# One copy for the turned hidden rows, halved late expert copies, and a bank of its own for the last shared chunk

**Profiler page.** The page is one execution under the profiler, slowest core; times in us unless marked ns, Lnnn a source line. Parts: engine busy times, 40 slices in busy tenths (PEclk is TensorE's granted clock), DMA queues, the critical chain, the costliest instruction groups (busy, mean ns, idle before and its releaser), DMA issues.

```text
span 908.9 us, 17285 instructions
## 1 busy us (share of the span) xinstructions
PE 890.4 (98%) x5590; PEld 796.8 (88%) x5590; DVE 565.1 (62%) x1381; ACT 495.0 (54%) x1379; POOL 280.0 (31%) x270
## 2 busy tenths in 40 slices
PE   8999999999999999999999999999998999999997
PEld 6898989889898989898988977888887899999886
DVE  6754553645445454545455656985778877776788
ACT  3545455555445454544454556566465776766732
POOL 3140400303104012034400035367765444444400
PEclk9899999999999999999999999999999999999999
DMA  6999999601000010012000030053937444447392
GB/s 198 336 304 275 292 278 282 154 1 53 1 27 26 1 53 1 1 53 94 25 1 22 10 148 4 33 172 129 348 121 264 112 124 129 120 126 234 119 307 93
DMA packets 81278, 115.15 MB, mean 127 GB/s; under 512 B 6953, under 2 KB 69806, under 8 KB 80944
## 3 DMA queue, kind: packets, MB, share of 16 engines
q1 hardware_dynamic: 38144, 55.80, 19.5%
q10 hardware_dynamic: 36192, 41.12, 17.1%
q0 software_dynamic: 6864, 17.19, 5.2%
HBM read 54.35 MB, written 59.60 MB: 125 GB/s over the span
## 4 chain that ended last, share of the span: by engine, by line
PE 88%; DVE 6%; ACT 3%; issue 1%; DMA 1%; POOL 0%; ACTq 0%; SPq 0%; DVEq 0%
PE bank L1565 52%; PE bank L1970 7%; PE bank L1672 6%; PE bank L1651 6%; PE bank L1660 3%; PE bank L1926 3%; PE bank L1986 3%; PE bank L1990 2%; PE bank L1951 2%; DVE hid_area L1002 1%; PE bank L1977 1%; PE bank L1573 1%; PE bank L1978 1%; PE bank L1582 1%; PE bank L1833 1%
## 5 line engine op out<-in xcount | busy, mean ns | idle before, releaser
L1002 DVE TENSOR_TENSOR hid_area<-bank,hid_area 112x128 fp32r<-112x128 f32 (+3 forms) x321 | 136.3, 425 | 144.6 <-ACT hid_area L749 117.1
L1565 PE MATMUL bank<-tok_area,arena_a 128*128 128x512 f32 x762 | 204.8, 405 | 0.0
L1565 PEld LDWEIGHTS bank<-tok_area,arena_a 128*128 128x128 f32 x762 | 137.0, 190 | 24.2
L732 ACT ACTIVATE work<-bank,negm 128x128 f32<-128x128 f32 x256 | 90.5, 367 | 92.0 <-DVE negm L1064 91.9
L725 ACT ACTIVATE work<-bank,bqk_sb 128x512 f32<-128x512 f32 x128 | 88.3, 690 | 72.8 <-PE bank L1565 70.2
L446 POOL TENSOR_TENSOR arena_a<-raw,fixed 128x512 fp32r<-128x512 f32 x21 | 22.3, 1062 | 285.3 <-DMA bv_sb<-in_bv 256.0
L1565 PE MATMUL bank<-arena_a,tok_area 128*128 128x256 f32 x768 | 109.2, 293 | 0.0
L666 POOL DMA_INDIRECT ys<-y_ring,dest x79 | 79.9, 1011 | 87.9 <-ACT y_ring L909 85.3
L1970 PE MATMUL bank<-wE,hid_area 128*128 x474 | 95.7, 337 | 4.9 <-DVE hid_area L1002 4.8
L1565 PEld LDWEIGHTS bank<-arena_a,tok_area 128*128 128x128 f32 x768 | 97.6, 194 | 0.0
L1565 PE MATMUL bank<-hid_area,x_area 128*128 128x512 f32 x384 | 96.1, 399 | 0.0
(11 more groups left out here) (191 smaller groups left out, 1588.7 us busy)
## 6 DMA issues: line engine op xcount, KB each, us to landing
hs<-h_even ACTq DMA_DIRECT2D x1, 36448.0 KB, 153.6
work<-hs SPq DMA_DIRECT2D x79, 134.0 KB, 2.3
we_raw<-in_we SPq DMA_DIRECT2D x16, 608.0 KB, 7.9
y_all<-ys SPq DMA_DIRECT2D x8, 1024.0 KB, 11.6
raw<-in_wqkv SPq DMA_DIRECT2D x8, 768.0 KB, 5.0
work<-in_x SPq DMA_DIRECT2D x4, 512.0 KB, 5.6
acc<-h_even SPq DMA_DIRECT2D x1, 2048.0 KB, 19.1
raw<-in_w SPq DMA_DIRECT2D x2, 1024.0 KB, 5.9
```

What stands on the lines that cost most here:

```text
L732: last = nc.scalar.activation(probs[:, m, i], SC_BANK[m][:, i * T:i * T + T], ACT.Exp, bias=negm[:, m, i:i + 1], scale=SCALE, accum_out=rs ...
L1002: return nc.vector.tensor_tensor(target, whole, high.bitcast(f32), ALU.subtract)
L1565: last = nc.tensor.matmul(out_ap, stationary(s), moving(m), start=start and i == 0, stop=stop and i == len(PARTS) - 1)
```

**Old kernel.**

| what | value |
|---|---|
| median of three runs | 908.04 us (906.6 to 908.83) |
| the profiled execution: its time, its span | 910.66 us, 908.9 us |
| PE busy | 890.4 us (98%) |
| DVE, ACT, POOL busy | 565.1, 495.0, 280.0 us |
| PE idle from 590 to 910 us, ended by DVE's low halves of block rows (L1970 after L1002) | 4.8 us, 9 times, longest 1.7 |
| copy of one expert's high half on ACT, 128x1216 (L787) | x15, mean 1211 ns |
| the two ACT copies of turned hidden rows (L900, L901) | means 278 and 260 ns |
| ACT copy of turned block rows, 128x256 (L888) | mean 377 ns |

**Computes.**

```python
logits = h @ router_w.T
probs = softmax(logits)
top_vals, top_idx = top_k(probs, 4)
top_vals = top_vals / maximum(top_vals.sum(-1), 1e-09)
comb = zeros((N, 16)).at[arange(N)[:, None], top_idx].add(top_vals)
g = einsum('nh,ehi->eni', h, w_gate)
u = einsum('nh,ehi->eni', h, w_up)
y = einsum('eni,eih->enh', silu(g) * u, w_down)
routed = einsum('enh,ne->nh', y, comb)
shared = silu(h @ sh_gate) * (h @ sh_up) @ sh_down
sg = sigmoid(h @ sh_gate_w)
return routed + sg * shared
```

**Change tried.** Three things change. The two ACT copies of the turned hidden rows (112x128 and 64x128) become one of 112x256; the second part's rows 64 to 111 that it now also writes are written again by the low half that follows. The high halves of the six late experts (9, 10, 12 to 15) are copied in two pieces of 128x608, one at the end of each of rounds 0 to 11, and DVE makes the matching low half one round later, one piece a round in rounds 1 to 12. In the last shared group the 64-wide chunk 23 gets bank 4 for its gate and up and a hidden tile of its own; PE does its gate and up ahead of the down product of chunk 20 instead of chunk 21; ACT and DVE do the steps of chunks 22 and 23 together, and DVE's three remaining adds come after the low half of chunk 23.

```diff
--- before.py
+++ after.py
...
 LOW_P = (EARLY, 5, 7, 8)
 HIGH_ORDER = (EARLY, 0, 1, 2, 3, 4, 6, 5, 7, 8, 9, 10, 12, 13, 14, 15)
+HALVED = (9, 10, 12, 13, 14, 15)
 LATE_LOADS = 10
 HS_ROWS = (E + 1) * ROWS
...
         hid_b_area = at("hid_b", 13824, 2048, f32r)
         act_b = at("act_b", 15872, 1024)
+        hid_end_area = at("hid_end", 16896, 1024, f32r)
         y_all = at("y_all", 17920, B * TOPK * D)
         R = E * 2 * EW
...
         sils = [a[:, :].rearrange("p (r n) -> p r n", r=2) for a in (sh_act, act_b)]
-        sh_hid = [hid_hl, hid_late]
+        hid_end = hid_end_area[:, :].rearrange("p (s n) -> p s n", s=2)
+        def hid_of(i):
+            return hid_end if i == SHARED - 1 else (hid_late if i >= FRONT else hid_hl)[:, pair_of(i)]
         y4 = y_all[:, :].rearrange("p (k b d) -> p k b d", b=B, k=TOPK)
...
         PROJ, SC_BANK, PT, OB, OP = bank[0:2], bank[2:4], bank[4], bank[5], bank[6:8]
         GATE, UP, DOWN = bank[0:2], bank[2:4], bank[6:8]
+        END_GATE = bank[4]
         LOGITS, POS, H_OUT = bank[4], bank[5], [bank[2:4], bank[2:4], bank[2:4], bank[6:8]]
         HT_B, GU_B, HIDT_B, Y_B = bank[4:6], bank[0:2], bank[2:4], bank[6:8]
...
         s_table = sem("s_table")
         s_we_high = sem("s_we_high")
+        s_we_high_half = sem("s_we_high_half")
         s_we_split_v = sem("s_we_split_v")
         s_we_split_p = sem("s_we_split_p")
...
-            r = pair_of(i)
-            return UP[r][:, :] if rows == P else GATE[r][0:rows, :]
+            return UP[pair_of(i)][:, :] if rows == P else gate_of(i)[0:rows, :]
         SUMS = (0, 0, 4, 4, 4, 3, 2, 4, 4, 4, 3, 0)
+        def gate_of(i):
+            return END_GATE if i == SHARED - 1 else GATE[pair_of(i)]
         def pair_of(i):
...
                 nc.scalar.activation(expert(e, 0), we_raw[e][:, :], ACT.Copy).then_inc(s_we_high, 1)
+            def high_expert_half(e, m):
+                n = HIGH_ORDER.index(e)
+                if m == 0:
+                    act.wait_ge(s_we_loaded[n % LATE_LOADS], 16 * (n // LATE_LOADS + 1))
+                part = slice(EW // 2 * m, EW // 2 * (m + 1))
+                nc.scalar.activation(expert(e, 0)[:, part], we_raw[e][:, part], ACT.Copy).then_inc(s_we_high_half, 1)
             def second_norm(g):
...
                     act.wait_ge(s_gated_up, i - 1)
                 r = pair_of(i)
-                nc.scalar.activation(sils[i >= FRONT][0:rows, r], GATE[r][0:rows, :], ACT.Silu).then_inc(s_silu, 1)
+                nc.scalar.activation(sils[i >= FRONT][0:rows, r], gate_of(i)[0:rows, :], ACT.Silu).then_inc(s_silu, 1)
             def shared_high(i):
...
                 rows = P if i % SC < SC_FULL else SC_LAST
                 act.wait_ge(s_gated_up, i + 1)
-                if i >= 2:
+                if 2 <= i < SHARED - 1:
                     act.wait_ge(s_sh_down, i - 1)
-                r = pair_of(i)
-                nc.scalar.activation(sh_hid[i >= FRONT][0:rows, r, 0], gated(i, rows), ACT.Copy)\
-                    .then_inc(s_hidden_high, 1)
+                nc.scalar.activation(hid_of(i)[0:rows, 0], gated(i, rows), ACT.Copy).then_inc(s_hidden_high, 1)
             def high_hT(i):
...
                 if i >= 2:
                     act.wait_ge(s_down_b, i - 1)
-                nc.scalar.activation(hidT_b[0:MAIN, i % 2, 0, 0:P], HIDT_B[i % 2][0:MAIN, 0:P], ACT.Copy)
-                nc.scalar.activation(hidT_b[0:REST, i % 2, 0, P:2 * P], HIDT_B[i % 2][0:REST, P:2 * P], ACT.Copy)\
+                nc.scalar.activation(hidT_b[0:MAIN, i % 2, 0, 0:2 * P], HIDT_B[i % 2][0:MAIN, 0:2 * P], ACT.Copy)\
                     .then_inc(s_hidT_high, 1)
...
                     high_expert(e)
-            later = {0: 9, 1: 10, 4: 12, 6: 13, 7: 14, 9: 15}
+            later = {2 * n + m: (e, m) for n, e in enumerate(HALVED) for m in range(2)}
             late = {70: 0, 71: 1, 73: 2, 74: 3, 76: 4, 77: 5}
             high_hT(1)
...
                     keep_y(i - 1)
                 if i in later:
-                    high_expert(later[i])
+                    high_expert_half(*later[i])
                 if i == 64:
                     act.dma_start(shw_b_raw[:, 0:2 * SC_FULL * SW].rearrange("p (c s w) -> p c s w", c=SC_FULL, s=2)[:, :, 1],
...
             shared_high(FRONT)
             late_high(7)
-            for i in range(FRONT + 1, SHARED):
+            for i in range(FRONT + 1, SHARED - 2):
                 shared_silu(i)
                 shared_high(i)
+            shared_silu(SHARED - 2)
+            shared_silu(SHARED - 1)
+            shared_high(SHARED - 2)
+            shared_high(SHARED - 1)
...
                 rows = P if i % SC < SC_FULL else SC_LAST
                 r = pair_of(i)
-                up = UP[r][:, :] if rows == P else GATE[r][rows:2 * rows, :]
+                up = UP[r][:, :] if rows == P else gate_of(i)[rows:2 * rows, :]
                 dve.wait_ge(s_silu, i + 1)
                 if rows == P:
...
                 rows = P if i % SC < SC_FULL else SC_LAST
                 dve.wait_ge(s_hidden_high, i + 1)
-                r = pair_of(i)
-                hid = sh_hid[i >= FRONT]
-                low = hid[0:rows, r, 1] if rows == P else hid[rows:2 * rows, r, 0]
-                low_half(low, gated(i, rows), hid[0:rows, r, 0]).then_inc(s_hidden_low, 1)
+                hid = hid_of(i)
+                low = hid[0:rows, 1] if rows == P else hid[rows:2 * rows, 0]
+                low_half(low, gated(i, rows), hid[0:rows, 0]).then_inc(s_hidden_low, 1)
             def keep_shared(g):
...
             def low_expert_half(e, m):
-                dve.wait_ge(s_we_high, HIGH_ORDER.index(e) + 1)
+                dve.wait_ge(s_we_high_half, 2 * HALVED.index(e) + m + 1)
                 part = slice(EW // 2 * m, EW // 2 * (m + 1))
                 ins = low_half(expert(e, 1)[:, part], we_raw[e][:, part], expert(e, 0)[:, part])
...
                     low_expert(e)
-            later = {1: ((9, 0), (9, 1)), 3: ((10, 0),), 4: ((10, 1),), 5: ((12, 0), (12, 1)), 7: ((13, 0), (13, 1)),
-                     8: ((14, 0),), 9: ((14, 1),), 11: ((15, 0), (15, 1))}
+            later = {2 * n + m + 1: ((e, m),) for n, e in enumerate(HALVED) for m in range(2)}
             late = {71: 0, 72: 1, 75: 2, 76: 3, 77: 4, 78: 5}
             low_hT(1)
...
                 nc.vector.tensor_tensor(here, here, y4[:, n, 2 * q:2 * q + 2], ALU.add).then_inc(s_summed, 1)
-            for i in range(FRONT, SHARED):
+            for i in range(FRONT, SHARED - 1):
                 sums = list(range(sum(SUMS[0:i - FRONT]), sum(SUMS[0:i - FRONT + 1])))
-                if i < SHARED - 1:
-                    shared_gated_up(i)
-                for a in sums[0:1]:
+                shared_gated_up(i)
+                if i == SHARED - 2:
+                    shared_gated_up(SHARED - 1)
+                for a in sums[0:1] if i < SHARED - 2 else ():
                     add_result(a)
                 shared_low(i)
...
                 if i == SHARED - 2:
-                    shared_gated_up(SHARED - 1)
-                for a in sums[1:]:
+                    shared_low(SHARED - 1)
+                for a in sums[1:] if i < SHARED - 2 else sums:
                     add_result(a)
                 if i == FRONT + SC:
...
                 if late and i <= FRONT + SC:
                     pe.wait_ge(s_late_split, max(i - FRONT + 2, 3))
-                if i >= 2:
+                if 2 <= i < SHARED - 1:
                     pe.wait_ge(s_silu, i - 1)
                     pe.wait_ge(s_hidden_low, i - 1)
                 for o in range(2 if c < SC_FULL else 1):
                     for k in range(KD):
-                        last = exact((GATE, UP)[o][r][:, :], lambda s: sh_gate_up(late, c, s, k, o),
+                        last = exact((gate_of(i), UP[r])[o][:, :], lambda s: sh_gate_up(late, c, s, k, o),
                                      lambda s: tok_b[:, g - FRONT_G, s, k] if late else tok_hl[:, g, s, k],
                                      k == 0, k == KD - 1)
...
                 elif c == 0:
                     pe.wait_ge(s_sh_kept, BG * g)
-                hid = sh_hid[i >= FRONT]
+                hid = hid_of(i)
                 for b in range(BG):
                     parts = PARTS if rows == P else ((0, 0), (0, 1))
                     for n, (s, m) in enumerate(parts):
                         last = nc.tensor.matmul(DOWN[b // 2][:, D * (b % 2):D * (b % 2) + D],
-                                                hid[:, pair_of(i), s, T * b:T * b + T],
+                                                hid[:, s, T * b:T * b + T],
                                                 sh_down(i >= FRONT, c, m),
                                                 start=c == 0 and n == 0 and b % 2 == 0,
...
             shared_gate_up(FRONT + 1)
             for i in range(FRONT, SHARED):
-                if i + 2 < SHARED:
+                if i + 2 < SHARED - 1:
                     shared_gate_up(i + 2)
```

(2 more changed lines are left out.)

**Predicted.** The prediction took TensorE to bound the kernel nearly everywhere, with VectorE setting the first fifteen rounds. From 908.0 us it took 1.6 us there and 0.8 us at the end, giving 905.6 us, range 903.6 to 907.6.

**After the run.** The edit hardly moved the run time (-0.31%).

The kernel after took 905.82 us (median of 20 runs, 904.36 to 908.73), the kernel before in the same sessions 908.8 us (20 runs, 906.6 to 911.16). The ratio is 0.9969 with a 95% interval of 0.996 to 0.9978, so the change saves 2.8 us, with 2.0 to 3.6 us inside the interval. The profiled execution of after took 906.1 us, with a span of 904.3 us.

The account below looks back on a forecast made before the run.

Parts of the forecast that it names:

- the first two chances: Whole kernel: chance 0.39 for faster by over 0.3%, and 0.55 for within 0.3%.
- Both hold up the turned rows: First fifteen rounds: ScalarE's 1.20 us expert copy and VectorE's 1.31 us low pair delay the next block's turned rows.
- VectorE still sets a round of 2.13 us, and more where destinations are computed: Early block rounds: one piece a round leaves VectorE's work unchanged, so it still bounds them; 1.6 us gained.
- 0.66 us for a low piece: Early block rounds: each of twelve low pieces takes VectorE about 0.66 us, before and after.
- 1.47 us for VectorE's other work of a round: VectorE's own work, 29.28 us in 19.9 rounds, leaves about 0.1 us too little for a piece.
- 4.0 us are to be had from 697.8 us on: 697.8 to 721.9 us: ten rounds took 24.1 us instead of 20.1; 1.6 us of the 4.0 comes back.
- The end gives 0.8 us: Last chunks: TensorE's 0.86 us wait for the last low half goes, VectorE's last step starts 0.8 us sooner.
- The single copy brings nothing: Steady rounds: saves ScalarE at most a few tenths of a microsecond a round, no gain by itself.
- A rival that fell: Twelve early rounds: loaded VectorE carries delays on, costing 3 us where 0.8 is won: 910.2 us; chance of slower 0.06.

Follow-up runs that it names:

- the pieces alone: The kernel before with only the late experts' copies cut into pieces, one a round on ScalarE and on VectorE; 907.32 us, ratio 0.9987.
- the last chunks alone: The kernel before with only the changes to the last shared chunks (gate and up order, bank, hidden tile, ScalarE and VectorE order); 907.2 us, ratio 0.9989.
- the single copy alone: The kernel before with only the two ScalarE copies of the turned hidden rows made one; 908.62 us, ratio 0.9993.
- the pieces on ScalarE alone: The kernel before with ScalarE's high halves in pieces, rounds 0 to 11, and VectorE's low pieces paired in every second round; 911.37 us in one run.

**Why the prediction was right.**

The forecast was 905.6 us from two terms, 1.6 us in the early block rounds and 0.8 us at the end. Measured were 905.82 us and a ratio of 0.9969 (0.996 to 0.9978), that is 2.8 us. Both terms have the right sign, and both name waits that the trace of before shows. In the stretches that repeat from trace to trace both came out smaller than forecast: 1.4 and 0.5 us. That the absolute time was met within 0.3 us is in part luck: the forecast started from 908.0 us, the median of three runs of before, which 20 runs put at 908.8 us. From its own start the forecast was a saving of 2.4 us. And the measured 0.31% lies at the line of 0.3% that separates the first two chances (0.39 and 0.55), with 0.22 to 0.4% inside the interval, so the runs do not decide between them.

**The main cause** is that the late experts' splitting goes in pieces on ScalarE and VectorE, one piece a round on each. With the pieces alone the stretch from block 5 to block 16 (from the start of TensorE's gate and up of one to that of the other) took 24.01 us against 25.42 us before, 1.4 us less, and the kernel ran at 0.9987 of before (0.9974 to 1.0). In a round ScalarE makes the high half and then VectorE the low half of the next block's turned (transposed) rows, and TensorE needs both. In before a whole copy of 1.21 us on ScalarE in front of that, or two low pieces of 1.49 us on VectorE, makes TensorE wait 0.18 to 0.37 us and lengthens the round from 2.0 to about 2.6 us, in five of the nine rounds from block 5 to block 14.

**"Both hold up the turned rows"** was right, and in the trace of before one can tell the two apart by who is ready first. The rounds that end at blocks 7 and 8, from its timeline:

```profile
702.96 1.21 ACT L787 ACTIVATE wE<-we_raw 128x1216 fp32r<-128x1216 f32 x1
...
704.06 0.38 ACT L888 ACTIVATE hid_area<-bank 128x256 fp32r<-128x256 f32 x1
...
704.47 0.42 DVE L1002 TENSOR_TENSOR hid_area<-bank,hid_area 128x256 fp32r<-128x256 f32 x1 [0.61 <-ACT hid_area L888]
...
705.19 0.38 ACT L888 ACTIVATE hid_area<-bank 128x256 fp32r<-128x256 f32 x1
705.67 1.49 DVE L1002 TENSOR_TENSOR wE<-we_raw,wE 128x608 fp32r<-128x608 f32 x2
...
707.08 0.42 DVE L1002 TENSOR_TENSOR hid_area<-bank,hid_area 128x256 fp32r<-128x256 f32 x1
```

Before block 7 VectorE is idle for 0.61 us until ScalarE, behind its whole copy, has made the high half. Before block 8 the high half is ready at 705.57 us and waits 1.51 us for VectorE's pair. The round to block 12 is of the first kind and the one to 14 of the second; in the one to 10 both are late, VectorE by 0.17 us more. So the stalls add up; they do not hide each other. With the low pieces alone spread over the rounds, the stretch from block 5 to 14 took 21.24 us against 21.38 us before: 1.56 us were won in the rounds to 8, 10 and 14, and 1.43 us lost in those to 9, 11 and 13, most of it where VectorE also computes destinations (once every four rounds it works out where the rows' results go). With ScalarE's copies cut too it took 20.01 us, 1.23 us less, of which 1.1 us came in the rounds to 7 and 12. With ScalarE's copies cut and VectorE's low pieces put in pairs in every second round it took 21.37 us; that schedule has five pairs in the stretch where before has three, so it does not show what cutting ScalarE's copies brings beside VectorE's old schedule, and no run does.

**"VectorE still sets a round of 2.13 us, and more where destinations are computed"**, put at 1.6 us of gain: in after, from block 4 to block 14, the rounds without destinations take 2.05 to 2.11 us, and those behind a computation of destinations 2.57, 2.71 and 2.71 us. In the timeline of after one reads why:

```profile
705.59 0.26 DVE L1479 TENSOR_TENSOR work<-work 128x16 f32<-128x16 f32 x2
705.88 0.19 DVE L1481 TENSOR_REDUCE work<-work 128x8 f32<-128x32 f32 x1
...
706.18 0.83 DVE L1022 TENSOR_TENSOR wE<-we_raw,wE 128x608 fp32r<-128x608 f32 x1
...
706.93 0.41 DVE L1022 TENSOR_TENSOR hid_area<-bank,hid_area 128x256 fp32r<-128x256 f32 x1
...
707.59 1.23 PE L1989 MATMUL bank<-wE,hid_area 128*128 x6 [0.46 <-DVE hid_area L1022]
```

ScalarE had the high half by 706.29 us, and VectorE, with destinations and a piece in one round, comes to the low half at 706.93 us. These three rounds still cost 2.0 us (0.57 + 0.71 + 0.71 over rounds of 2.0). The plain rounds were better than forecast and these were worse. Before had no low piece in the rounds with destinations; whether leaving them free again would win this time back was not run. The forecast's 0.66 us for a low piece, half of the 1.31 us of a pair on the chain, was too small as well: a piece takes 0.79 us alone and a pair 1.49 us. Its 1.47 us for VectorE's other work of a round is a mean that already contains the destinations of every fourth round, so a plain round has less of it.

**"4.0 us are to be had from 697.8 us on", and 1.6 us of them come back.** These ten rounds go from block 4 to block 14, and they took 24.1 us in before and 22.5 us in after, the forecast 1.6 us. But the first of them does not repeat: from block 4 to 5 before took 2.72 us, and 2.12 us with the same code in the kernel with the last chunks alone. The nine rounds from block 5 on, which do repeat, had 3.3 us to give and gave 1.4 us. Block 0 to 5, where the weights still arrive, took 12.81 to 15.06 us in eight traces.

**"The end gives 0.8 us"** is the term that was mis-sized: from chunk 22's gate and up to VectorE's last step the time fell from 10.31 to 9.80 us, 0.51 us, and the same 9.80 us with the last chunks' part alone. The wait of 0.86 us that TensorE had before the last down product did go. But gate and up of chunk 23, set ahead of the down product of chunk 20, moves that product back, and ScalarE's high copy of chunk 22 waits for it, since it writes the tile that the product reads; everything on VectorE behind it moved too. With a tile of its own for chunk 22 the stretch took 9.55 us.

**"The single copy brings nothing"** held within what could be measured: alone 0.9993 (0.9982 to 1.0004). Two copies had means of 278 and 260 ns, the single one 386 ns (64 of them in rounds from 722 to 852 us). The Trainium skill, "ScalarE: Activation LUTs", section "What ACT_TABLE_LOAD costs", gives an activation with immediate scale and bias 186 ns plus 0.833 ns a column, and lets two back to back overlap by 93 ns. By that the single copy of 256 columns is 399 ns and a pair of 128 columns 492 ns, an estimate from that page. The traces agree roughly for the single one with 386 ns; the pair is shorter than that, 432 ns on average from the start of the first to the end of the second. So the copy saves about 0.05 us a round here. ScalarE has idle time in these rounds (busy 70% from 740 to 780 us in before), so the saving ends there.

**A rival that fell:** that VectorE, with a piece in each of twelve rounds, would carry each delay on. After the 2.71 us round behind block 8 the next rounds of after took 2.05, 2.11 and 2.05 us, so no delay was carried on.

**What the terms leave.** Most of the scatter between executions follows the granted clock of TensorE that is listed with each run: of after, the six runs at 1.0 took 904.36 to 904.87 us, and the five at 0.996 took 905.82 to 907.62 us. Fitting all timed runs with one common slope on that clock and one level for each kernel puts, beside the 29 runs of before from the later session, the whole change at -2.47 us (0.44 either way), the pieces alone at -1.42 (0.51), the last chunks alone at -0.62 (0.52) and the single copy alone at -0.11 (0.51). That is a fit made afterwards, and its intervals take the runs as independent. Its three parts sum to -2.15 us, which agrees with the whole within these intervals. The two stretches that were traced give 1.5 + 0.5 = 2.0 us of the measured 2.8 us. The runs of after also had a higher granted clock on average, 0.9973 against 0.9963, for which the fit takes 0.5 us (0.54 us for each 0.001); whether that is chance or comes of the change is open. Whether the single copy is worth up to some tenths of a microsecond stays open: block 16 to 66 took 100.17 to 100.46 us in the three kernels that have it and 100.25 to 101.11 us in the five that do not, which overlap.

**What to carry to other kernels.**

When filler work runs on two engines that feed the bound engine one after the other, look at each slow round for the engine that came last: here ScalarE alone held up two rounds, VectorE alone two, and both one. A sum over nine rounds that stays the same (21.38 and 21.24 us) can hide 1.5 us won in some rounds and lost in others. Spread pieces over the rounds, but look at what else those rounds carry: a piece beside the destinations cost 0.6 to 0.7 us. Before moving a matmul ahead of others, look at which tile the displaced one frees, and who waits to write it. And read a gain only over rounds that repeat from kernel to kernel; of the first rounds here one took 2.15 us in one execution and 3.49 us in another with equal code, a difference nearly as large as what the pieces bring.

**What the runs showed of the hardware.**

**A wait of under two microseconds can be followed by the lower clock, or not.** In all traces TensorE waits before the gate and up of block 3. These are the first matmuls behind that wait, in after, in after with chunk 22 in its own tile (the same code in these rounds), in the pieces alone and in the single copy alone (four timelines, each with the wait in brackets):

```profile
693.91 1.23 PE L1989 MATMUL bank<-wE,hid_area 128*128 x6 [1.80 <-DVE hid_area L1022]
```

```profile
693.72 1.92 PE L1991 MATMUL bank<-wE,hid_area 128*128 x6 [1.74 <-DVE hid_area L1024]
```

```profile
693.58 1.55 PE L1978 MATMUL bank<-wE,hid_area 128*128 x6 [1.73 <-DVE hid_area L1011]
```

```profile
696.49 2.12 PE L1969 MATMUL bank<-wE,hid_area 128*128 x6 [2.95 <-DVE hid_area L1001]
```

Windows of the single copy alone around it, and of the pieces on ScalarE alone behind its wait of 1.94 us (PEclk is the number behind POOL's):

```profile
693.30:696.49 3.19, 0.24 (x4) 0.01 (x1) 1.81 (x6) 2.22 (x6) 1.15 (x2) 0.94 1.03 425
696.49:698.00 1.51, 1.51 (x5) 1.51 (x6) 1.47 (x4) 1.49 (x3) 0.60 (x1) 0.50 1.01 419
```

```profile
724.01:727.19 3.18, 3.17 (x15) 3.06 (x16) 1.14 (x5) 0.79 (x4) 0.71 (x1) 0.60 0.13 42
```

The same six matmuls take 1.23, 1.92, 1.55 and 2.12 us. In the last case the granted clock was 0.50, the lower of the two levels (1.2 GHz), from 696.49 to 698.00 us, and the round took 3.40 us instead of about 2.0; behind the 1.94 us wait the clock averaged 0.60 over the round, which took 3.18 us. The Trainium skill, "TensorE: Matmul & The Clock Gate", section "What's actually happening", has the same two levels and nothing between; by that, means such as 0.60 are mixtures in time, and the 0.50 stretch agrees. The first two kernels have equal code here and nearly equal waits (1.80 and 1.74 us), and yet the round behind it took 2.15 us at a granted clock of 1.00 in one execution and 3.49 us at 0.54 in the other.

**Small VectorE steps beside GpSimd's splitting are slow.** In after the two 128x16 products of the destinations took 1.54 us at 690.99 us, while GpSimd was splitting expert weights (687.71 to 693.28 us), and 0.26 us in later rounds:

```profile
687.71 5.57 POOL L671 TENSOR_TENSOR wE<-we_raw,wE 128x304 fp32r<-128x304 f32 x7
...
690.99 1.54 DVE L1479 TENSOR_TENSOR work<-work 128x16 f32<-128x16 f32 x2
```

The Trainium skill, "GPSIMD Engine Reference", section "Specifications", says that GpSimd shares its SBUF interfaces with VectorE and contends with VectorE's instructions that have two SBUF inputs. These products have two, and the trace agrees. In the seven other traces, too, they took 1.54 or 1.55 us beside that splitting and 0.26 to 0.33 us in all later rounds. Busy DMA queues do not explain it: the DMA share was 1.02 from 689.70 to 693.90 us, and also from 696.40 to 697.00 us, where the products took 0.26 us. No run took GpSimd's work away, so the cause is argued and not shown. It comes just ahead of the wait before block 3.
